# Two transformer blocks on one core: the attention's projection moved one slot later, between the score pairs, and the second norm's cast moved behind the exponentials

**Profile.** How to read it: one execution, slowest core, us unless ns; L and a number is a source line. 1 busy time by engine, 2 the same in 40 slices (tenths; PEclk the granted TensorE clock), 3 DMA queues, 4 the chain that set the end, 5 groups by cost and what they waited for, 6 DMA issues and landing times.

```text
span 176.5 us, 5028 instructions
## 1 busy us (share of the span) xinstructions
PE 159.5 (90%) x1823; PEld 129.2 (73%) x1823; DVE 114.3 (65%) x307; ACT 117.6 (67%) x237; POOL 95.0 (54%) x259
## 2 busy tenths in 40 slices
PE   7998988999898999879897989999999999888993
PEld 6575876777786767668675878878787767677893
DVE  6669478896796765345165987977977775433222
ACT  3346578898798866673566656978899667664220
POOL 8469578668542758644777353566454425440000
PEclk9999999999999999999999999999999999999999
DMA  5939513134233200045000002330330000000111
GB/s 138 302 126 241 210 25 100 59 104 90 84 100 107 97 4 2 4 126 189 0 0 0 6 0 61 119 96 14 100 102 4 0 4 0 4 0 19 34 35 51
DMA packets 10134, 12.15 MB, mean 69 GB/s; under 512 B 878, under 2 KB 9718, under 8 KB 10110
## 3 DMA queue, kind: packets, MB, share of 16 engines
q1 hardware_dynamic: 9790, 11.76, 22.5%
q10 hardware_dynamic: 320, 0.07, 0.2%
HBM read 11.01 MB, written 0.81 MB: 67 GB/s over the span
## 4 chain that ended last, share of the span: by engine, by line
PE 60%; DVE 17%; POOL 8%; issue 7%; ACT 6%; POOLq 0%; DVEq 0%; ACTq 0%
DVE nm L721 9%; PE S L1045 8%; PE S L931 8%; PE bank L999 8%; PE bank L1063 8%; PE bank L1028 4%; PE bank L878 4%; PE bank L899 3%; ACT Pr L506 3%; PE S L872 3%; PE bank L983 3%; PE bank L889 3%; PE bank L911 2%; PE bank L1014 2%; POOL rstd L377 2%
## 5 line engine op out<-in xcount | busy, mean ns | idle before, releaser
L721 DVE TENSOR_REDUCE nm<-S 128x8 f32<-128x1024 f32 x32 | 38.8, 1218 | 2.8 <-PE S L922 2.3
L506 ACT ACTIVATE Pr<-S 128x1024 f32<-128x1024 f32 x32 | 32.8, 1026 | 3.5 <-PE S L931 3.2
L393 POOL TENSOR_TENSOR HS<-hf,HS 128x128 fp32r<-128x128 f32 x29 | 13.3, 459 | 35.2 <-ACT HS L464 35.1
L931 PE MATMUL S<-Q2T,KT 32*128 32x128 f32 x256 | 21.1, 282 | 4.1 <-DVE nm L721 3.0
L931 PEld LDWEIGHTS S<-Q2T,KT 32*128 32x128 f32 x256 | 16.9, 185 | 10.3 <-ACT Pr L506 7.0
L1063 PE MATMUL bank<-w,GE 128*128 128x144 f32 (+1 forms) x160 | 22.7, 289 | 1.0 <-DVE HS L686 0.9
L1045 PE MATMUL S<-HTM,w 128*128 128x512 f32 x80 | 23.0, 413 | 0.1
L1063 PEld LDWEIGHTS bank<-w,GE 128*128 128x128 f32 (+1 forms) x160 | 21.1, 190 | 2.2 <-ACT GE L536 1.4
L922 PE MATMUL S<-KT,Q1T 27*128 27x128 f32 x256 | 19.8, 283 | 0.5 <-DVE KT L715 0.5
L999 PE MATMUL bank<-Pr,V 128*32 128x128 f32 x512 | 18.3, 277 | 1.2 <-ACT Pr L506 1.0
L377 POOL TENSOR_TENSOR rstd<-veps,mhalf 128x1 f32<-128x1 f32 x32 | 17.8, 556 | 2.7
(11 more groups left out here) (103 smaller groups left out, 330.6 us busy)
## 6 DMA issues: line engine op xcount, KB each, us to landing
MOD<-ada_scratch SPq DMA_DIRECT2D x12, 432.0 KB, 3.7
MOD<-ada_scratch SPq DMA_DIRECT2D x2, 864.0 KB, 6.9
wada<-in_w_ada SPq DMA_DIRECT2D x4, 216.0 KB, 4.4
raw<-in_w_fc SPq DMA_DIRECT2D x2, 288.0 KB
w<-in_w_fc SPq DMA_DIRECT2D x2, 288.0 KB
out_x<-X SPq DMA_DIRECT2D x8, 72.0 KB, 1.6
raw_q<-in_w_qkv SPq DMA_DIRECT2D x2, 216.0 KB
X<-in_x SPq DMA_DIRECT2D x1, 360.0 KB, 5.4
```

The lines of the kernel that those rows point to most:

```text
L393: nc.gpsimd.tensor_tensor(hs[:, LO_A:LO_A + P], h[:, 0:P], hs[:, 0:P].bitcast(F32), ALU.subtract)
L506: nc.scalar.activation(Pr[:, half * HALF:(half + 1) * HALF], S2[:], ACT.Exp, scale=SCALE).then_inc(exp_done[half], 1)
L721: nc.vector.tensor_reduce(nm[:, n % 2, half * H // 2:(half + 1) * H // 2], s1_bank(b, half)[:].rearrange("p (h t) -> p h t", t=T), AX.X, A ...
L931: last = nc.tensor.matmul(S2[:, k * BANK + g * T:k * BANK + (g + 1) * T], KT[r, n % 3, c], Q2T[r, c], start=True, stop=True)
```

**Starting point.**

- median of 3 runs: 178.86 us (178.3 to 179.44)
- profiled execution, its own time: 178.4 us
- its span in the profile: 176.5 us
- PE busy: 159.5 us (90%)
- PE weight loads: 129.2 us (73%)
- ACT busy: 117.6 us (67%)
- DVE busy: 114.3 us (65%)
- POOL busy: 95.0 us (54%)
- chain that ended last, by engine: PE 60%, DVE 17%, POOL 8%, issue 7%, ACT 6%
- one exponential (ACT L506), 32 of them: 1026 ns
- one maximum (DVE L721), 32 of them: 1218 ns

**Task.**

```python
ada = silu(c) @ W_ada + b_ada
shift_msa, scale_msa, gate_msa, shift_mlp, scale_mlp, gate_mlp = split(ada, 6)
h = layernorm(x) * (1 + scale_msa) + shift_msa
q, k, v = heads(h @ W_qkv + b_qkv)
o = softmax(q @ k.T / 3) @ v
x = x + gate_msa * (o @ W_proj + b_proj)
h = layernorm(x) * (1 + scale_mlp) + shift_mlp
x = x + gate_mlp * (gelu(h @ W_fc1 + b_fc1) @ W_fc2 + b_fc2)
```

**Patch.** For elements 0 to 4 of each layer, the projection, its evacuation ahead of it, its gate and its residual move from slot b+2 to slot b+3. The projection now stands between pair x and pair y, behind qkv and `transpose_ot`, which also moves there from ahead of pair x. `transpose_o` moves from between the pairs to the end of the slot, and its `evac_o` is now in the next slot, ahead of the first exponential. On DVE, `normalise` moves behind the second maximum of pair x. For the last elements the order is that of before or close to it. From slot 5 on, `high_part`, `scale_mlp` and `shift_mlp` of the second norm move behind the second exponential (ACT) and behind the maximum of pair y (DVE). In slots 6 and 7 `transpose_h` moves from ahead of pair x to between the pairs, where two keep-warm matmuls on b5 are replaced by one on b6.

```diff
@@ norms
-            return (norms(i), []) if i == B else (norms(i)[0:1], norms(i)[1:])
+            return (norms(i), []) if i >= B else ([q for q in norms(i) if q < B], [q for q in norms(i) if q >= B])
@@ POOL slot
-                if 0 <= i - 2 < B:
+                if 0 <= i - 3 < B - 3:
+                    add_residual(n - 3, i - 3)
+                if i >= B - 1:
                     add_residual(n - 2, i - 2)
@@ ACT slot
-                for q in transposes(i)[0:1]:
+                for q in transposes(i)[0:1] if not B - 2 <= i < B else []:
...
                     evac_q1(n0 + i + 1)
+                if 0 <= i - 3 < B - 3:
+                    evac_o(n0 + i - 3)
...
                     exp_half(n0 + i - 1, 0)
+                if B - 2 <= i < B:
+                    evac_htm(q0 + transposes(i)[0], n0 + transposes(i)[0] - B)
                 if 0 <= i + 2 < B:
                     split_qkv(n0 + i + 2)
-                if 0 <= i - 2 < B:
+                if i in (B, LAST):
                     evac_o(n0 + i - 2)
                 for q in split_norms(i)[0]:
                     high_part(q0 + q)
...
                     exp_half(n0 + i - 1, 1)
+                if i == B - 1:
+                    high_part(q0 + norms(i)[0])
                 if 0 <= i < B:
                     evac_q2(n0 + i)
+                if i == B - 1:
+                    evac_o(n0 + i - 2)
...
                     evac_ot(n0 + i - 1)
-                for q in split_norms(i)[1]:
+                for q in split_norms(i)[1] if i != B - 1 else []:
                     high_part(q0 + q)
@@ DVE normalise and slot
                 dve.wait_ge(t4_done, n + 1)
+                if n > 0:
+                    dve.wait_ge(proj_done, n)
...
-                if 0 <= i - 2 < B:
+                if i == LAST:
                     normalise(n - 2)
...
                     split_max(n)
+                if 0 <= i - 3 < B - 3:
+                    gate(n - 3, i - 3)
+                if 0 <= i - 2 < B - 1:
+                    normalise(n - 2)
...
-                if 0 <= i - 2 < B:
+                if i >= B - 1:
                     gate(n - 2, i - 2)
@@ PE transpose_ot, transpose_o and slot
                 if b > 0:
-                    pe.wait_ge(mul_done, n)
+                    pe.wait_ge(o_evac, n)
+                    pe.wait_ge(mul_done, n if b >= B - 2 else n - 1)
...
                 pe.wait_ge(norm_done, n + 1)
+                if n > 0:
+                    pe.wait_ge(mul_done, n)
...
-                for q in transposes(i)[0:1]:
+                for q in transposes(i)[0:1] if not B - 2 <= i < B else []:
...
-                if 0 <= i - 2 < B:
-                    transpose_ot(l, i - 2, n - 2)
                 if 0 < i < B and (l > 0 or i > 1):
                     pair_x(i, n)
-                if i == B:
-                    fc1(l, 0, 0)
                 if i > 0 and 0 <= i + 2 < B:
                     qkv(l, i + 2, q0 + i + 2, n + 2)
                 if B - 2 <= i < B:
-                    pe.wait_ge(ht_evac, q0 + i + 4)
-                    keep_warm(b5, 2)
+                    pe.wait_ge(ht_evac, q0 + transposes(i)[0])
+                    transpose_h(q0 + transposes(i)[0])
                 if 0 <= i - 2 < B:
+                    transpose_ot(l, i - 2, n - 2)
+                if i == B:
+                    fc1(l, 0, 0)
+                if 0 <= i - 3 < B - 3:
+                    project(l, i - 3, n - 3)
+                if B - 2 <= i < B:
+                    pe.wait_ge(kt_evac, min(n + 2, n - i + B))
+                    keep_warm(b6, 1)
+                if i in (B, LAST):
                     transpose_o(n - 2)
                 if 0 <= i <= B:
                     pair_y(i, n)
...
-                if 0 <= i - 2 < B:
+                if i in (B, LAST):
                     project(l, i - 2, n - 2)
+                if i == B - 1:
+                    transpose_o(n - 2)
...
                         values(i - 1, n - 1, half)
+                if 0 <= i - 2 < B - 3:
+                    transpose_o(n - 2)
+                if i == B - 1:
+                    project(l, i - 2, n - 2)
```

**Effect.** The edit cost 1.7% of the run time.

The changed kernel takes 181.93 us (median, 181.32 to 183.33) against 178.82 us: 1.017 times as long, 95% interval 1.0126 to 1.0215. It was forecast to be 2.9 us faster and is 3.1 us slower. The profiled execution took 181.32 us, with a span of 179.5 us.

What follows compares the result with a forecast made beforehand. TensorE's idle time was taken as the bound, at most 5.5 us from reordering alone. Gains of about 5.7 us less 2.8 us of new waits gave 2.9 us net, so 178.9 - 2.9 = 176.0 us, range 173.6 to 178.8.

Steps and rivals of the forecast that it cites:

- a slot is worth only what TensorE idles in it: Where the change acts, TensorE is 90% busy and heads the chain of waits; reordering alone can give at most 5.5 us.
- TensorE's wait of 3.0 us for the maxima: Ahead of pair y: qkv, first transpose and projection between the pairs cover the maximum; all 3.0 us counted as recovered.
- the 1.4 us in which TensorE waits behind normalise: TensorE's idle time ahead of the output's second transpose; all 1.4 us counted as recovered.
- the cast behind slot 7's second exponential: ScalarE idles 1.14 us for the second norm's h; exponential and second values start sooner, perhaps 0.4 us in each layer.
- the values meet their exponential earlier: Slot's other side: second half of the values meets pair y's exponential 1.03 us earlier; 0.2 us in about 10 slots, 2 us.
- the output's copy, 0.39 us, ahead of the first exponential: Evacuation on a ScalarE nearly full from slot 4 on; charged 0.1 us in 8 slots, 0.8 us.
- The way to a slower kernel that the prediction named: ScalarE sets the pace: evacuation delays the first exponential in 10 slots, about 181.5 us; slower by over 1% given 0.09.
- 5.7 us of gains: Sum over TensorE's waits for maxima, normalise and exponentials plus the earlier cast, about 5.7 us, before 2.8 us of charges.
- 5.5 us the most: TensorE's idle time ahead of pair y and the output's second transpose, together the most that reordering alone can give.
- the three waits: TensorE's idle time on maxima (3.0 us), behind normalise (1.4 us) and on exponentials (1.1 us, half of it counted).
- The 0.56 us for the projection's issue: Between the pairs: the projection, 0.72 us with its tail, takes about 0.56 us of issue, within an estimated 1.8 us.

**Why the prediction was wrong.**

The main cause of the measured outcome: the change adds the residual of an element one slot later and leaves it, in GpSimd's program order, behind the low part of the second norm, which waits for a cast that the change also moved later. VectorE's next statistics need the residual, so VectorE stands idle for it, 13.9 us in all against 3.0 us, three times 1.68 us at the slot ends of layer 0, ahead of everything else it does. With the residual alone moved ahead of the low part, the changed kernel took 178.02 us instead of 181.93 us, 0.9988 times the kernel before instead of 1.017 times. This order costs 3.3 us by the ratios and 3.9 us between the medians: the whole of the loss.

The step that failed is the premise that a slot is worth only what TensorE idles in it. The prediction summed TensorE's waits and charged ScalarE's copy, but it put the move of the residual, and with it VectorE and GpSimd, at nothing. The diff shows who reads the residual and what stands ahead of it: `add_residual` for element i-3 comes behind `low_part`, the low part waits for `high_part`, and `stats` of the next norm waits for `x1_done`. GpSimd was busy for only 54% of the kernel before. In the changed kernel it stood idle for 3.98 us ahead of one low part, for 3.12 us of them with the operand of the residual behind it ready.

The Trainium skill, "PSUM — Partial Sum Buffer", section "Engine vs sequencer instructions", states that the queues of ScalarE, VectorE and GpSimd are strict first in, first out. The traces agree: with its operand ready at 50.08 us the residual started at 53.92 us, behind the waiting low part, and at 50.12 us once it stood ahead of it.

The other steps, point by point:

- That the projection between the pairs fills TensorE's wait of 3.0 us for the maxima: right in kind, wrong in size. The exponentials up to slot 7 came 1.35 us sooner in layer 0 and, counted from that layer's first one, 0.54 us in layer 1. But VectorE itself started maxima late, behind the statistics, and the wait was still 2.5 us. With the residual ahead of the low part it was 1.0 us.
- That the 1.4 us in which TensorE waits behind normalise are recovered: wrong, and it could have been seen. The wait is two stalls of 0.7 us, one in the last slot of each layer, where the diff keeps normalise and the second transpose in their old order:

```profile
73.69 0.44 PE L1020 MATMUL bank<-consts,o 128*128 128x128 f32 x2 [0.69 <-DVE o L741]
```

  After the change both stalls were still there, with two of 0.2 us more in slot 7: 1.8 us. The total of a row was credited without looking at where its instances lie.
- That the cast behind slot 7's second exponential is worth 0.4 us a layer: not borne out. From the exponential before it to that one it was 2.64 us before and 2.40 us after in layer 0, 0.24 us less, but 2.64 and 2.78 us in layer 1. With only the second norm's part of the change the kernel took 178.95 us beside 178.5 us, no measurable gain. Yet with this part left out the rest of the change took 183.87 us: h then comes later, and ScalarE stood idle 1.23 and 1.61 us for it, in slots 6 and 7, with the exponential behind.
- That the values meet their exponential earlier, 0.2 us in ten slots, 2 us of new wait: this wait rose from 1.0 to 2.7 us, but that the number is close is luck. It has four instances and not ten. Two were there before, at 0.5 us each. Of the two new ones one stands in slot 8, behind the exponential that came late there, and only the other, of 0.67 us, is of the kind that was forecast:

```profile
72.35 0.65 PE L1015 MATMUL bank<-Pr,V 128*32 128x128 f32 x16 [0.95 <-ACT Pr L508]
127.96 0.64 PE L1015 MATMUL bank<-Pr,V 128*32 128x128 f32 x16 [0.67 <-ACT Pr L508]
```

- That the output's copy, 0.39 us, ahead of the first exponential delays pair y by 0.8 us in all: TensorE's wait of pair y for exponentials, 1.1 us before, has no row left after the change. The way to a slower kernel that the prediction named, ScalarE setting the pace through this copy, did not happen. Its 181.5 us lie close to the measured 181.93 us by coincidence.
- The sum itself takes 5.7 us of gains where it had called 5.5 us the most: 4.95 us come from the three waits and 0.8 us, from the cast, from outside them. The 0.56 us for the projection's issue stand in no row; TensorE's next row starts 0.65 us behind it.

With the residual moved ahead of the low part, a gain of the size that was forecast did appear, and was then given back. Between the first exponential and slot 7's second the kernel with the residual ahead of the low part gained 1.60 us in layer 1, and at that point of layer 0 it was 1.79 us ahead of the kernel before: 3.4 us in all, against a forecast of 2.9 us. By slot 8's second exponential 2.04 and 1.09 us of this were lost again. In layer 0, putting a weight split of 1.62 us on GpSimd ahead of element 5's residual instead of behind it brought that exponential forward by 1.11 us (177.23 us in all, 0.9883 times the kernel before, 0.9818 to 0.9949). What remains, 0.9 us in each layer, lies between slot 7's second exponential and slot 8's first, which are 3.63 and 3.64 us apart instead of 2.73 us. There the projection of element 5 now stands on TensorE behind the values and ahead of the last pair x. This was read from the timeline and not tried.

**What to carry to other kernels.**

When a step is moved later in a software pipeline, list who reads its result and what stands ahead of it on every engine that carries it on; an instruction that is ready but stands behind a waiting one is late by the whole wait, however idle its engine is. Put what others wait for ahead of what itself waits. And before crediting a wait's total as gain, look at where its instances lie: those in places that the change leaves alone stay.

**What the runs showed of the hardware.**

The granted clock of TensorE can fall for a few microseconds in one execution and not in another of the same program. Of 19 executions of the kernel before that were timed together, 16 had a mean clock of 0.998 to 1.00 and took 177.9 to 178.9 us; three had 0.99 and took 179.7 to 180.2 us. With the changed kernel and the residual ahead of the low part it was seven at 1.00 (177.65 to 178.25 us) and three at 0.99 (178.9 to 179.3 us). So a mean of 0.99 goes with about 1.3 us.

The profiles show such a dip between the layers in the execution of the kernel with the second norm's part alone, and none in that of the kernel before. Windows of the first (from:to us, length, busy of each engine, granted clock, DMA share, GB/s):

```profile
90.00:95.00 5.00, 4.05 (x24) 3.17 (x23) 3.14 (x8) 3.61 (x8) 4.05 (x9) 1.00 0.00 0
95.00:100.00 5.00, 4.58 (x34) 4.31 (x35) 3.54 (x6) 2.11 (x6) 2.77 (x8) 0.66 0.02 5
```

and of the kernel before:

```profile
90.00:95.00 5.00, 4.00 (x23) 3.13 (x23) 3.16 (x9) 3.65 (x8) 4.13 (x9) 1.00 0.00 0
95.00:100.00 5.00, 4.55 (x50) 4.14 (x50) 3.90 (x9) 3.29 (x7) 3.36 (x10) 1.00 0.01 2
```

A mean of 0.66 of 2.4 GHz in that stretch means that part of it ran at the lower level of 1.2 GHz. TensorE had been about as busy before it in both (4.05 and 4.00 of 5 us), so these rows don't tell what set it off. The place is not always the same: with the projection's part alone it lay at 150 to 160 us (0.72 and 0.94). The exponentials of the kernel with the second norm's part alone were 0.15 us behind those of the kernel before at the end of layer 0's attention and 1.51 us behind at the start of layer 1's: the dip lies between, and 1.4 us is what it goes with. A difference of 1 us between two single profiles of this kernel is therefore read stretch by stretch, not from the ends.
